# Cross-attention and top-2 expert layer: first expert's last rows picked by a 0/1 product, units split earlier, x of pair two and a final branch moved

## The edit

1. First expert. Its rows of the first three pairs are loaded from `slots` into a new tile `early` as soon as the third pair is scattered. TensorE transposes them into two PSUM banks as products with the identity, after the last logits. The rows of the last pair are added in the same banks by a product with a matrix of ones and zeros (`pick`), which VectorE makes by comparing each token's place with 0..255. So the first expert's products no longer read `xe`; `xe` of expert 0 is still loaded, for the weights and token numbers.
2. Units 0 to 2 are split within the last pair (the third one's residual after it), and LG is 3 instead of 6.
3. x of pair two is loaded after the first weight, and its statistics and norm stand ahead of the first projections' residuals on VectorE.
4. GpSimd's residuals of v stand behind the second norm of the pair.
5. GpSimd's value load and branch stand ahead of the last send, which is awaited by SyncE at the end.

```diff
+        early = at("early", [128, 2, RW], F32, o_s + 4128)
-        LG = GU - 2
+        LG = 3
+        def pe_early(pe, E):
+            pe.wait_ge(expd, NB)
+            for h in range(2):
+                nc.tensor.matmul(E[h][:, :], zero[0:1, 0:64].bitcast(BF16), zero[0:1, 0:256].bitcast(BF16),
+                                 start=True, stop=False)
+            pe.wait_ge(early_in, 16)
+            for k in range(KT):
+                for t in range(2):
+                    c = k % 2 * CAP + 128 * t
+                    last = nc.tensor.matmul(E[k // 2][:, c:c + 128], early[:, t, 128 * k:128 * k + 128], ident[:, :],
+                                            start=False, stop=False)
+            last.then_inc(early_T, 1)
+        def pe_pick(pe, E):
+            for a in range(2):
+                pe.wait_ge(lr_lo, a + 1)
+                pe.wait_ge(pick_ok, a + 1)
+                for k in range(KT):
+                    o = E[k // 2][:, k % 2 * CAP:k % 2 * CAP + CAP]
+                    nc.tensor.matmul(o, lrh[a][:, 128 * k:128 * k + 128], pick[a][:, :], start=False, stop=False)
+                    last = nc.tensor.matmul(o, lrl[a][:, 128 * k:128 * k + 128], pick[a][:, :], start=False,
+                                            stop=a == 1 and k % 2 == 1)
+                    if a == 1 and k % 2 == 1:
+                        last.then_inc(e_T, 1)
...
             pe_logits(pe, PAIRS - 1)
+            pe_early(pe, SC)
             pe_prefix(pe, PAIRS - 1)
-            pe.wait_ge(rows_ok, PAIRS)
-            nc.tensor.matmul(PJ[0][0:S, 0:8], ones[:, :], mnew[:, :], start=True, stop=True).then_inc(total, 1)
-
-            pe.wait_ge(xe_in[0], 16)
-            pe_eT(0, 0, R)
-            pe_eT(0, 1, SC[0])
-            pe.wait_ge(most_ok, 1)
-            pe_gu(pe, 0, 0)
+            pe_pick(pe, SC)
+            nc.tensor.matmul(T[2][0:S, 0:8], ones[:, :], mnew[:, :], start=True, stop=True).then_inc(total, 1)
+            pe_gu_first(pe)
...
# ScalarE, last pair: hi_u(0, 0) after do_o(A); hi_u(0, 1), hi_u(0, 2) after hi_o(B); then
+            hi_lr(0)
+            hi_lr(1)
+            x2T_out(NB - 1, 1, T[1])
             second_row(NB - 2, 0)
-            x2T_out(NB - 1, 1, T[1])
             second_row(NB - 1, 1)
             gap(PAIRS - 1)
-            for u in range(NG):
-                hi_u(0, u)
-            hi_e(1, 0, 0, R)
-            hi_e(2, 0, 1, SC[0])
-            for u in range(NG, LG):
-                hi_u(0, u)
+            hi_first(0)
+            hi_first(1)
...
# VectorE, start
             lo_w(0, 1)
+            dve.wait_ge(x_in[2], 16)
+            for b in range(2, 4):
+                stat_x(b)
+            var_x(2)
+            dve.wait_ge(x_T, 2)
+            norm_x(1)
             lo_pj(0, 0, SC[0])
...
# VectorE, last pair
+                if not more:
+                    lo_u(0, 0)
                 lo_o(A, 0, T[1])
...
                 lo_o(B, 1, T[2])
+                if not more:
+                    lo_u(0, 1)
                 x2_stats(A, 0, PJ[0])
...
             x2_norms(NB - 1, 1)
+            lo_lr(0)
+            lo_lr(1)
             topk(PAIRS - 1)
+            picks()
             rows(PAIRS - 1)
...
# GpSimd
-                if more:
-                    lo_v(A + 2, 0)
                 rstd_x2(A, 0)
                 rstd_x2(B, 1)
                 if more:
+                    pool.wait_ge(x2_norm, B + 1)
+                    lo_v(A + 2, 0)
                     lo_v(A + 3, 1)
...
-            for n in range(NE):
+            for n in range(NE - 1):
                 add_y(n, n % 2)
             pool.wait_ge(most_ok, 1)
             longest = pool.value_load(mosti[0:1, 0:1], min_val=0, max_val=TOK)
             with pool.If(longest > CAP):
...
+            send_y(NE - 1, 1)
...
# SyncE
+            sp.wait_ge(vn_mm, NB)
+            for a in range(2):
+                sp.wait_ge(scattered[a], 32 * (PAIRS - 1))
+            sp.dma_start(early[:, :, :], slots[0:CAP, :].rearrange("(t p) w -> p t w", p=128)).then_inc(early_in, 16)
...
+            load_ahead(0, range(2))
             sp.wait_ge(x2_out, 16 * NB + 16 * 2)
             for a in range(2):
                 sp.wait_ge(scattered[a], 32 * PAIRS)
             load_xe(0, 0)
+            sp.wait_ge(early_T, 1)
             load_xe(ER, 1)
-            load_ahead(0, range(LG))
+            load_ahead(0, range(2, LG))
```

More of the change, by code:

```diff
@@ L112, in build_kernel @@
         gwT = sb("gwT", [128, KT, NE], F32)
+        iotar = sb("iotar", [S, CAP], F32)
+        away = sb("away", [S, 2], F32)
+        place = sb("place", [S, 2], F32)
+        iotari = at("iotari", [S, CAP], I32, top[0])
+        pick = [sb(f"pick{a}", [S, CAP], F32R) for a in range(2)]
         xr = sb("xr", [S, 2, 2, RW], F32)
@@ L145, in build_kernel @@
         oTl = [sb(f"oTl{a}", [128, KT, S], F32R) for a in range(2)]
+        lrh = [at(f"lrh{a}", [S, D], F32R, top[0] + a * D * 4) for a in range(2)]
         xn = [sb(f"xn{a}", [S, D], F32) for a in range(2)]
+        lrl = [at(f"lrl{a}", [S, D], F32R, o_e + a * D * 4) for a in range(2)]
         assert top[0] <= nc.sbuf_usable_end, (top[0], nc.sbuf_usable_end)
@@ L202, in build_kernel @@
         wchain = sem("wchain")
-        rows_sent = sem("rows_sent")
+        early_in, early_T = sem("early_in"), sem("early_T")
+        lr_hi, lr_lo, pick_ok = sem("lr_hi"), sem("lr_lo"), sem("pick_ok")
         block = stack.enter_context(nc.Block())
@@ L317, in build_kernel, with pe_gu_first @@
         YB = [[SC[0], SC[1]], [T[0], T[1]]]
+        def pe_early(pe, E):
[21 more added lines that the diff above has]
+                        last.then_inc(e_T, 1)
+        def pe_gu_first(pe):
+            pe.wait_ge(u_lo, 1)
+            for w in range(2):
+                o = PJ[0][:, w * CAP:(w + 1) * CAP]
+                for k in range(KT):
+                    if w == 0 and k % 2 == 0:
+                        pe.wait_ge(e_lo, k // 2 + 1)
+                    c = slice(w * D + 128 * k, w * D + 128 * k + 128)
+                    nc.tensor.matmul(o, uh[0][:, c], eh[0][:, k, :], start=k == 0, stop=False)
+                    nc.tensor.matmul(o, uh[0][:, c], el_[0][:, k, :], start=False, stop=False)
+                    last = nc.tensor.matmul(o, ul[0][:, c], eh[0][:, k, :], start=False, stop=k == KT - 1)
+            last.then_inc(gu_mm, 1)
         def pe_gu(pe, it, u):
@@ L570, in body @@
                     hi_pj(p + 1, 0, SC[0])
+                else:
+                    hi_u(0, 0)
                 if p == 0:
@@ L583, in body, with hi_lr, hi_first @@
                     hi_v(A + 3, 1)
+                else:
+                    hi_u(0, 1)
+                    hi_u(0, 2)
                 x2T_out(A, 0, T[0])
+            def hi_lr(a):
+                act.wait_ge(x2_norm, NB - 1 + a)
+                copy(lrh[a][:, :], xr[:, a, 0, 0:D], lr_hi)
+            def hi_first(h):
+                act.wait_ge(e_T, h + 1)
+                copy(eh[0][:, 2 * h:2 * h + 2, :], SC[h][:, :].rearrange("p (k s) -> p k s", k=2), e_hi)
             def hi_u(it, u):
@@ L596, in y_out @@
                 act.wait_ge(y_free, 2 * it + e + 1)
+                if e == 0:
+                    act.wait_ge(xe_in[0], 16 * (it + 1))
                 for t in range(2):
@@ L778, in rows, with lo_u, lo_e, lo_lr @@
                 v.tensor_copy(idx[:, :], rowf[:, :]).then_inc(rows_ok, 1)
+            def lo_u(it, u):
+                dve.wait_ge(u_hi, it * UB + u + 1)
+                lo(ul[u % GU][:, :], ng[u % NG][:, :], uh[u % GU][:, :], u_lo)
+            def lo_e(n, e, t, bank):
+                dve.wait_ge(e_hi, n)
+                lo(el_[e][:, :, 128 * t:128 * t + 128], bank[:, :].rearrange("p (k s) -> p k s", k=KT),
+                   eh[e][:, :, 128 * t:128 * t + 128], e_lo)
+            def lo_lr(a):
+                dve.wait_ge(lr_hi, a + 1)
+                lo(lrl[a][:, :], xr[:, a, 0, 0:D], lrh[a][:, :], lr_lo)
+            def lo_first(h):
+                dve.wait_ge(e_hi, h + 1)
+                lo(el_[0][:, 2 * h:2 * h + 2, :], SC[h][:, :].rearrange("p (k s) -> p k s", k=2),
+                   eh[0][:, 2 * h:2 * h + 2, :], e_lo)
+            def picks():
+                v.tensor_scalar(away[:, :], mboth[:, :, 0], -2.0 * ROWS, 2.0 * ROWS, ALU.mult, ALU.add).then_inc(vchain, 1)
+                chain[1] += 1
+                dve.wait_ge(prefix, PAIRS)
+                dve.wait_ge(vchain, chain[0] + chain[1])
+                link(v.tensor_tensor(place[:, :], R[0:S, 16:32].rearrange("s (a e) -> s a e", a=2)[:, :, 0], away[:, :],
+                                     ALU.add))
+                for a in range(2):
+                    v.tensor_scalar(pick[a][:, :], iotar[:, :], place[:, a:a + 1], None, ALU.is_equal)\
+                        .then_inc(pick_ok, 1)
             for b in range(2):
@@ L808, in body @@
                 lo_vn(B, 1, PJ[1])
-                if more:
-                    if p < 2:
```

(41 more changed lines are left out.)

## The program it belongs to

```
x = x + attention(layernorm(x), keys and values from ctx and from x itself)     # 8 x 112 tokens, D = 512
h = layernorm(x)
logits = h @ gate.T ; two best of 8 experts, softmax weights over the two
out = x + sum over the two experts of w * (silu(h @ gate_e) * (h @ up_e)) @ down_e   # I = 1024
```

## The kernel as it stood

| | |
|---|---|
| three runs, median (lowest to highest) | 498.21 us (495.99 to 498.83) |
| profiled execution, time / span | 496.97 us / 495.2 us |
| TensorE matmul busy | 442.6 us (89%) |
| VectorE busy | 303.9 us (61%) |
| ScalarE busy | 207.6 us (42%) |
| GpSimd busy | 94.2 us (19%) |
| DMA | 87.87 MB, mean 177 GB/s |

### One profiled run, no edit

How to read it: one execution, slowest core, us unless ns; L and a number is a source line. 1 busy time by engine, 2 the same in 40 slices (tenths; PEclk the granted TensorE clock), 3 DMA queues, 4 the chain that set the end, 5 groups by cost and what they waited for, 6 DMA issues and landing times.

```text
span 495.2 us, 7632 instructions
## 1 busy us (share of the span) xinstructions
PE 442.6 (89%) x2965; PEld 398.7 (81%) x2965; DVE 303.9 (61%) x519; ACT 207.6 (42%) x279; POOL 94.2 (19%) x122
## 2 busy tenths in 40 slices
PE   2996999999999860899999999999999999999990
PEld 2964877877887640799999999999999999999980
DVE  5466755755654454777676677677677676777220
ACT  3453733623543223644544444544445444345010
POOL 4005250471272413000200200200200201002002
PEclk9997999999999985699999999999999999999996
DMA  8952797432556134965585775765955855852103
GB/s 278 358 166 65 214 236 175 160 86 63 164 138 256 55 100 121 374 235 191 173 268 169 224 233 191 196 236 172 264 191 191 266 182 178 255 181 28 19 0 47
DMA packets 26638, 87.87 MB, mean 177 GB/s; under 512 B 2544, under 2 KB 8688, under 8 KB 26608
## 3 DMA queue, kind: packets, MB, share of 16 engines
q1 hardware_dynamic: 23024, 79.60, 49.9%
q0 software_dynamic: 3584, 7.88, 7.9%
HBM read 73.02 MB, written 14.45 MB: 177 GB/s over the span
## 4 chain that ended last, share of the span: by engine, by line
PE 77%; DVE 8%; issue 5%; POOL 5%; ACT 3%; DMA 2%; POOLq 0%; SPq 0%; DVEq 0%; ACTq 0%
PE PJ L210 14%; PE PJ L212 14%; PE PJ L211 14%; PE SC L343 3%; PE SC L344 3%; PE SC L345 3%; PE T L343 3%; PE T L344 3%; PE T L345 3%; PE SC L210 3%; PE SC L211 3%; PE SC L212 3%; PE T L218 2%; POOL slots L992 2%; POOL vl L962 2%
## 5 line engine op out<-in xcount | busy, mean ns | idle before, releaser
L210 PE MATMUL PJ<-eh,uh 128*128 128x256 f32 x512 | 145.5, 284 | 1.5 <-DVE el L658 1.5
L212 PE MATMUL PJ<-eh,ul 128*128 128x256 f32 x512 | 145.4, 284 | 0.0
L211 PE MATMUL PJ<-el,uh 128*128 128x256 f32 x512 | 145.4, 284 | 0.0
L658 DVE TENSOR_TENSOR ul<-ng,uh 128x1536 fp32r<-128x1536 f32 x64 | 112.3, 1758 | 14.5 <-ACT uh L464 9.4
L210 PEld LDWEIGHTS PJ<-eh,uh 128*128 128x128 f32 x512 | 98.5, 192 | 4.6 <-issue 1.9
L211 PEld LDWEIGHTS PJ<-el,uh 128*128 128x128 f32 x512 | 98.9, 193 | 2.5
L212 PEld LDWEIGHTS PJ<-eh,ul 128*128 128x128 f32 x512 | 98.5, 192 | 0.0
L464 ACT ACTIVATE uh<-ng 128x1536 fp32r<-128x1536 f32 x64 | 94.5, 1480 | 1.2 <-DMA ng<-in_units 1.2
L604 ACT ACTIVATE hs<-PJ 128x256 f32<-128x256 f32 x64 | 24.6, 384 | 153.6 <-PE PJ L212 153.6
L872 DVE TENSOR_TENSOR hf<-PJ,hs 128x256 f32<-128x256 f32 x64 | 27.2, 424 | 74.5 <-ACT hs L604 74.5
L1025 POOL DMA_INDIRECT out<-ys,yidx x16 | 27.3, 1708 | 220.6 <-ACT ys L599 218.2
(11 more groups left out here) (166 smaller groups left out, 727.8 us busy)
## 6 DMA issues: line engine op xcount, KB each, us to landing
ng<-in_units SPq DMA_DIRECT2D x64, 768.0 KB, 4.6
vs<-in_ctxn SPq DMA_DIRECT2D x8, 768.0 KB, 4.3
kTs<-in_ctxT SPq DMA_DIRECT2D x8, 750.0 KB, 4.6
slots<-zero SPq DMA_DIRECT2D x8, 514.0 KB, 12.9
xe<-slots SPq DMA_DIRECT2D x8, 514.0 KB, 7.4
wTs<-in_weights SPq DMA_DIRECT2D x8, 512.0 KB, 8.7
out<-x_all SPq DMA_DIRECT2D x8, 224.0 KB, 3.5
x_all<-in_x SPq DMA_DIRECT2D x1, 896.0 KB, 16.9
```

The lines of the kernel that those rows point to most:

```text
L210: nc.tensor.matmul(o, lh(k), rh(k), start=k == 0, stop=False)
L211: nc.tensor.matmul(o, lh(k), rl(k), start=False, stop=False)
L212: last = nc.tensor.matmul(o, ll(k), rh(k), start=False, stop=k == n - 1)
L658: v.tensor_tensor(o, whole, hi.bitcast(F32), ALU.subtract).then_inc(s, 1)
```

## A guess before measuring

TensorE was taken to bound the kernel wherever it has operands, leaving gains only where it stands still: hand-over 11 + start 3.5 + end 2.5 = 17 us, to 481 us, range 475 to 489.

## Measured

The kernel now needs 4.5% less time.

475.04 us, median of four runs (473.97 to 477.03), against 498.38 us for the kernel before in the same comparison: a ratio of 0.9551, 95% interval 0.9523 to 0.9579. The profiled execution has a span of 472.2 us, 23.0 us shorter. TensorE is busy 445.1 us of it, nearly as long as before; what went is idle time.

A forecast was written before the change was run, and what follows sets the result against it.

The forecast's parts named there:

- Hand-over: Last prefix product to first expert product: scatter and reload leave the path, 6.4 us replace 17.3, a gain of 11 us.
- The 16 pick products: At the hand-over: 16 products of 256 columns at clock 0.50, each twice 0.12 us, costing 3.8 us.
- the split: At the hand-over: a high and a residual pass, about 1.4 us, estimated from a 0.70 us pass.
- place and first comparison: At the hand-over: the comparisons that make the pick matrix cost about 1.0 us.
- the residuals of two units in VectorE's last pair: At the hand-over: 0.5 us added for a unit's residual in VectorE's last pair.
- the early transposes: At the hand-over, ahead of the prefix: they add 0.5 us.
- Start: TensorE's 7.8 us wait for a norm of x comes early; v's residuals and busier VectorE and loads leave 3.5 us gain.
- The step that failed: Whole kernel: TensorE is busy throughout 210 to 470 us, so gains come only at start, hand-over and end.
- End: Branch and value load go under the last send's flight; of 3.62 us of issue and what follows, 2.5 us gained.
- The lead of three units: Experts: three units instead of six no longer hide splits and loads; 0.45 us wait for each of 64 units, 510 us.

## Afterwards

### Why the prediction was right in direction and too small

The kernel went from 498.38 to 475.04 us, 23.3 us, where 17 were forecast (481 us, range 475 to 489): the time lies at the range's edge. That it lies inside is partly luck: four more executions of the same kernel had a median of 472.49 us, below the range, and the 1.8 us by which the hand-over fell short hid part of the 7.2 us that start and pairs gave beyond the forecast. The main cause is that the rows of the first expert no longer go through DRAM between the last pair and the experts: with scatter, reload and transposes put back alone the kernel took 485.33 us, 10.3 more. The earlier x of pair two is next (put back alone 481.52 us, +6.5), then the order of GpSimd's residuals of v (put back alone 477.58 us, +2.5; 4.1 within the pairs by the trace) and the branch (put back alone 476.84 us, against 472.49 for the changed kernel on the same chip; 2.64 us of it at the end by the trace).

- **Hand-over: forecast 11 us, 9.2 by the traces.** The mechanism was right, and most terms were. The forecast put 6.4 us in the place of 17.3 us, from the last prefix product to the first expert product; the 17.3 are 16.95, since the row that ends at 184.95 us is the first of five prefix products, and the last ends at 185.33 us. The 16 pick products took 178.02 to about 181.6 us, 3.6 us (forecast 3.8), the split 180.96 to 182.43 us, 1.5 us (forecast 1.4), place and first comparison with their issue 0.7 us (forecast 1.0); from the last prefix product to the first expert product it is now 5.1 us. For the residuals of two units in VectorE's last pair 0.5 us were counted; with the order of v's residuals put back, but these units' residuals kept, the pairs took 132.55 us against 132.39 before the change, so hardly 0.2 us shows. The term that was mis-sized is the early transposes, forecast at 0.5 us on the path: VectorE has chosen the experts at 173.95 us, and the prefix product starts at 176.91 us, because zeroing and transposes stand ahead of it on TensorE and last from 172.35 to 176.91 us, most of it at half clock: 3.0 us on the path. With the transposes left out alone the kernel took 473.97 us, no clear gain; in its profiled execution the clock fell 3 us sooner and the logits ahead were slower, so what the transposes cost in the whole is open.
- **Start: forecast 3.5 us, 6.75 by the traces.** The forecast read the longest of TensorE's waits for a norm of x (`xn`), 7.8 us, as the wait of pair two, and took off about half for the residuals of v that the attention needs too. That wait is the kernel's very first, for the first x, and is still there (7.73 us). Pair two's was 4.93 us, and it went whole: the residuals took 0.3 us back. Most of it was not the late x but the norm's pass on VectorE: it began 0.08 us after GpSimd's first residuals of v and took 3.92 us, where the median pass takes 0.54 us, so about 3.4 us (an estimate, the difference of the two) were lost to the same contention as in the pairs, below. What came on top was the clock: it was granted at 0.50 from 40 to 46 us, after that idle time, and at 1.00 in the changed kernel, so that eight transposes took 1.76 us that now take 0.93, and five attention products 0.43 us each instead of 0.23.
- **Pairs: forecast nothing, 3.9 us by the traces.** The step that failed is that the change could gain only at the start, at the hand-over and at the end; the new place of GpSimd's residuals of v had no term. The list of waits had another row, six waits of TensorE for the second norm, 5.9 us in all, which the sum passed over; 2.8 us of it, in the last pair, are still there. In each of the first three pairs VectorE's second norm pass, 0.55 us alone, took 2.3 to 2.4 us because it began while GpSimd worked on residuals of v, and ended 0.3 us after the last of them; and in the second pair GpSimd's power for the first norm stood behind residuals as well, 3.9 us of waiting for VectorE (2.5 us of waiting are left there, now behind the landing of sends). Put back alone, the order on GpSimd brought both back, and with them all of the 3.9 us; the two were not parted. The Trainium skill, "SBUF — State Buffer", section "Who interferes with whom", says that a `tensor_scalar` in a two-port mode and a GpSimd instruction contend for a shared port pair and that the later one is blocked; 2.31 us beside the residuals against 0.54 us ahead of them agrees with it as to the blocking; in which mode the pass ran no run here shows. The traces go further than one instruction: the pass began about 1.7 us after the first of three residuals of 1.26 us each, and it was let in only behind the third.
- **End: forecast 2.5 us, 2.64 by the traces.** Load and branch, which followed the landing of the last send, now stand ahead of its issue; the forecast had them under its flight.
- **The lead of three units** was the way named to a slower end, 510 us. It costs nothing that shows: TensorE is busy 279.65 of 280 us in the experts' stretch.

### What to carry to other kernels

Go through every row of the waits of the engine that bounds the kernel and place each in time before using it: a longest wait of 7.8 us belonged to the first instruction, and the cause of a row of six short waits was worth 3.9 us. When a pass of VectorE takes several times as long as its median, look at what GpSimd does beside it: here 3.92 and 2.3 us instead of 0.54, each time until GpSimd's residuals were through. Work put on a bounding engine "behind" a short chain of another engine is free only as long as that chain lasts; 4.6 us of zeroing and transposes stood ahead of a product whose operand came after 1.6, though leaving the transposes out gave no clear gain. A chain through DRAM of a few rows can be replaced by a product with ones and zeros on the rows still in SBUF, at the price of its columns (3.6 us for 16 products at half clock).

### What the runs showed of the hardware that was not expected

The time of one and the same kernel goes with TensorE's granted clock. Over the eight executions of the changed kernel the time falls with nearly every step of the mean granted clock: 477.03 us at 0.973, 475.97 at 0.975, 474.1 at 0.978, 473.97 and 474.0 at 0.979, 472.41 at 0.983, 472.56 at 0.984, 472.25 at 0.987. In both profiled ones the clock fell from 2.4 to 1.2 GHz between 172 and 173 us, after TensorE's waits for the norms of the last pair; it was back within 186 to 187 us in the one, and 4 us sooner in the other (first a stretch of the one, 472.2 us, then two of the other, 470.8 us):

```profile
186.00:187.00 1.00, 1.00 (x10) 1.00 (x10) 0.00 (x0) 0.00 (x0) 0.00 (x0) 0.95 0.51 144
...
173.00:182.00 9.00, 8.26 (x39) 7.65 (x38) 3.12 (x20) 0.80 (x2) 2.80 (x5) 0.50 0.64 230
182.00:184.00 2.00, 1.36 (x11) 1.38 (x12) 1.80 (x6) 1.95 (x3) 1.39 (x3) 0.92 0.56 177
```

From the first expert product to the last result the two took 279.67 and 278.12 us. Why it came back sooner in one stays open, and for the six executions that were not profiled it is not shown where the clock was lost. A difference of 1 to 2 us between single runs of kernels like this can be that alone.
